# W1's last row subtracted on GpSimd instead of VectorE in a cross-attention and expert-layer kernel

## The edit

The eight subtractions move from VectorE's program to GpSimd's. Experts 0 and 1 stand between the two parts of the key bias selects, experts 2 to 5 after the second part and ahead of the first scatter, expert 6 after the first four scatters of the first group, and expert 7 after its other four. Operands, shapes and the signal given are the same.

```diff
-        LESS_LAST = {2: {2: (0,), 16: (1,), 17: (2,), 21: (3,)}, 3: {3: (4,), 5: (5,), 7: (6,), 9: (7,)}}
...
         def gpsimd(eng):
...
+            def less_last(e_):
+
+                if e_ % H == 0:
+                    eng.wait_ge(ld_w1[e_ // H], 16 * (1 + H))
+                eng.tensor_tensor(cols(w1f, e_)[0:D - 1, :], cols(w1f, e_)[0:D - 1, :], w1_last[e_][0:D - 1, :],
+                                  ALU.subtract).then_inc(s_w1x, 1)
+
             for n in range(2):
+                if n == 1:
+                    less_last(0)
+                    less_last(1)
                 c, first = (FIRST, 0) if n == 0 else (TILES - FIRST, FIRST)
                 from_act(eng, f"key_bias{n}")
                 for b in range(c // 2):
...
                 t.then_inc(s_sel, 1)
+            for e_ in range(2, E - 2):
+                less_last(e_)
...
                         if g < GROUPS - 1 or k == 0:
                             payload_out(g, k, i)
+                    if g == 0:
+                        less_last(E - 2 + k)
...
-            def w_less_last(e_):
-                if e_ % H == 0:
-                    eng.wait_ge(ld_w1[e_ // H], 16 * (1 + H))
-                eng.tensor_tensor(cols(w1f, e_)[0:D - 1, :], cols(w1f, e_)[0:D - 1, :], w1_last[e_][0:D - 1, :],
-                                  ALU.subtract).then_inc(s_w1x, 1)
-
...
             def weights(n, place):
-                for e_ in LESS_LAST.get(n, {}).get(place, ()):
-                    w_less_last(e_)
                 for c in CENTRE.get(n, {}).get(place, ()):
                     w_centred(c)
```

## What the kernel has to compute

```python
def ffn(x, Wr, br, W1, b1, g1, be1, W2, b2, g2, be2):   # E = 8, K = 2, D = 128, F = 512
    xt = x.reshape(-1, D)
    p = softmax(xt @ Wr + br)
    probs, idx = top_k(p, K)
    probs = probs / probs.sum(axis=-1, keepdims=True)
    h = einsum('td,edf->etf', xt, W1) + b1[:, None, :]
    h = layernorm(relu(h), g1, be1)
    y = einsum('etf,efd->etd', h, W2) + b2[:, None, :]
    y = layernorm(relu(y), g2, be2)
    gate = (one_hot(idx, E) * probs[..., None]).sum(axis=1)
    return einsum('te,etd->td', gate, y)

x = x + xattn(ctx, ctx, layernorm(x), ...)     # x: (16, 256, 128), ctx: (16, 64, 128)
x = x + ffn(layernorm(x), ...)
```

## Baseline

| What | Value |
| --- | --- |
| median of 3 runs | 327.03 us |
| lowest, highest | 326.63, 328.52 us |
| the profiled execution's own time | 326.95 us |
| its span in the profile | 325.3 us |
| TensorE matmul busy | 259.9 us (80%) |
| VectorE busy | 232.6 us (72%) |
| ScalarE busy | 212.0 us (65%) |
| GpSimd busy | 190.2 us (58%) |
| mean granted TensorE clock | 0.892 |

### One profiled run, no edit

One profiled execution on the slowest core, in us unless ns is written; L12 is line 12 of the kernel. 1 busy time (PEld: TensorE's weight loads), 2 busy tenths in 40 slices (PEclk: granted clock), 3 DMA queues, 4 the chain that ended last, 5 costly groups with the idle time before them and its releaser, 6 DMA issues.

```text
span 325.3 us, 10282 instructions
## 1 busy us (share of the span) xinstructions
PE 259.9 (80%) x2960; PEld 206.0 (63%) x2960; DVE 232.6 (72%) x1091; ACT 212.0 (65%) x795; POOL 190.2 (58%) x300
## 2 busy tenths in 40 slices
PE   3998947899385737549977789998888888989995
PEld 3455835556273714229866688898787878879631
DVE  1688738443476384668776678898798888989975
ACT  2458435728282738726776678798698888989830
POOL 9403727572717172739466667677766666767660
PEclk9998569569859595958999999999999999999998
DMA  6993851211311311334331232233221685541337
GB/s 187 345 298 115 257 191 49 66 59 41 119 39 57 105 50 51 91 73 126 75 75 46 59 69 56 62 67 71 53 67 34 183 139 127 133 116 37 100 120 243
DMA packets 48676, 34.56 MB, mean 106 GB/s; under 512 B 26871, under 2 KB 42743, under 8 KB 48620
## 3 DMA queue, kind: packets, MB, share of 16 engines
q1 hardware_dynamic: 38972, 22.80, 26.2%
q0 software_dynamic: 6592, 9.00, 9.8%
q10 hardware_dynamic: 3056, 2.11, 2.1%
HBM read 15.11 MB, written 12.02 MB: 83 GB/s over the span
## 4 chain that ended last, share of the span: by engine, by line
PE 35%; ACT 20%; issue 17%; another core or an unknown queue 16%; DVE 9%; DMA 1%; DVEq 1%; ACTq 1%
PE bank L721 22%; PE bank L725 11%; ACT rh L1353 3%; ACT xt L1204 2%; ACT cxT L1376 2%; ACT ex L1181 2%; ACT vv L1365 2%; DVE kq L1894 1%; ACT rg L1388 1%; DVE vo L1901 1%; DMA wr<-in_L_ffn_Wr 1%; ACT square_mask L1360 1%; DVE cx L1931 1%; PE bank L778 1%
## 5 line engine op out<-in xcount | busy, mean ns | idle before, releaser
L667 POOL DMA_INDIRECT slot_rows<-pay,pos x64 | 65.1, 1018 | 62.2 <-DVE pay L1765 45.1
L679 POOL DMA_INDIRECT answers<-vo,words_of x71 | 70.6, 994 | 44.4 <-ACT vo L1395 31.7
L1353 ACT ACTIVATE rh<-bank 128x512 f16<-128x512 f32 x71 | 41.6, 586 | 27.0 <-remote 19.5
L721 PE MATMUL bank<-kb_room,w1h 128*128 128x128 f16 x568 | 57.1, 222 | 1.2 <-issue 1.0
L725 PE MATMUL bank<-w2h,rh 128*128 x284 | 51.7, 220 | 2.6 <-ACT rh L1353 2.3
L721 PE MATMUL bank<-kb_room,w1l 128*128 128x128 f16 x284 | 52.6, 222 | 0.5 <-issue 0.5
L725 PE MATMUL bank<-rh 128*128 128x129 f16 x284 | 51.7, 220 | 0.5 <-issue 0.5
L725 PE MATMUL bank<-w2l,rh 128*128 x284 | 51.6, 220 | 0.0
L725 PE MATMUL bank<-w2h,kq 128*128 x284 | 40.8, 222 | 13.1 <-DVE kq L1894 7.3
L1894 DVE SCALAR_TENSOR_TENSOR kq<-bank,rh 128x512 f16<-128x512 f32 x71 | 47.9, 675 | 0.5 <-ACT rh L1353 0.4
L1901 DVE CUSTOM_DVE_ANT_0 vo<-bank,square_mask 128x257 f32<-128x257 f32 x71 | 29.9, 421 | 24.3 <-ACT square_mask L1360 22.5
(11 more groups left out here) (259 smaller groups left out, 645.5 us busy)
## 6 DMA issues: line engine op xcount, KB each, us to landing
x_tok<-in_x SPq DMA_DIRECT2D x8, 256.0 KB, 7.3
w1f<-in_L_ffn_W SPq DMA_DIRECT2D x2, 1024.0 KB, 9.4
pay<-pay SPq DMA_DIRECT2D x8, 256.0 KB
w1f<-answers SPq DMA_DIRECT2D x8, 256.0 KB
w2f<-answers SPq DMA_DIRECT2D x8, 256.0 KB, 3.3
kb_room<-slot_rows SPq DMA_TRANSPOSE x71
words_of<-slot_rows POOLq DMA_DIRECT2D x71, 1.0 KB
answers<-vo,words_of POOLq DMA_INDIRECT x71
```

The lines of the kernel that those rows point to most:

```text
L667: eng.indirect_dma_start(slot_words, bass.IndirectOffsetOnAxis(ap=pos[:, g % 2, k, i:i + 1], axis=0), pay[g % 2][:, k, i, :].bitcast(U32), ...
L679: eng.indirect_dma_start(answers, bass.IndirectOffsetOnAxis(ap=words_of[:, j % NW, 0:1], axis=0), z[j % NZ], None).then_inc(s_ans[j % NZ], 16)
L721: return eng.matmul(dst, lhsT, rhs, start=start, stop=stop)
L1353: eng.activation(rh_all(j), psH[j % 3][:, :].rearrange("p (c n) -> p c n", c=FC), ACT.Relu).then_inc(s_rh, 1)
```

## A guess before measuring

The prediction took a chain of latencies through TensorE, ScalarE and VectorE, not a full engine, as the bound. It summed -0.75 + 0.4 to about -0.4 us, giving 326.6 us, 8 times in 10 between 324.2 and 328.8 us.

## Measured

The edit cost 3.4% of the run time.

The changed kernel takes 338.09 us in the median, the kernel before 327.78 us in the same comparison: a ratio of 1.0339, 95% interval 1.0294 to 1.0384. It is slower by about 11 us (9.6 to 12.6 us by that interval). The profiled execution took 338.21 us with a span of 336.5 us.

The account below looks back on a forecast made before the run.

Parts of the forecast that it names:

- The price to VectorE: Small VectorE operations from 28 us to the payload releasing the W2 loads: up to 0.9 us lost, counted as 0.4 us.
- GpSimd's idle time: Room on GpSimd before its selects (10.89 us) and from 27.8 to 33.2 us; four 1.0 us subtractions end at about 32 us.
- The gain: Eight operations, 5.5 us in all, taken off VectorE; 0.5 to 1 us was to reach the end.
- ScalarE's wait in the third pass: ScalarE idle 2.57 us up to 55.8 us, hiding most of about 2 us from VectorE's four operations there.
- The way to the other side: GpSimd's subtractions slow VectorE by the full 0.9 us, delaying W2 loads and growing ScalarE's long wait: about 329 us.
- ScalarE's long wait in the second pass: ScalarE idle 5.63 us up to 45.0 us for an unnamed queue; could move along and grow if W2 loads came late.

## Review

### Why the prediction was wrong

The main cause, outright: GpSimd ran four subtractions in a row, each of which reads two inputs from SBUF, and an addition of VectorE with two SBUF inputs that had come up as they began waited for all four of them, 5.86 us instead of 0.21 us, on the path that leads to the first payload and to everything behind it. This accounts for about half of the loss of about 11 us. The other half goes with taking the subtractions off VectorE and putting them into GpSimd's queue of scatters; that it is lost without the long hold is shown, and how is shown only in part.

**The price to VectorE: the term that was mis-sized.** The prediction read, from small operations that took 0.21 us beside GpSimd's selects and 0.16 us without them, that VectorE would lose at most 0.9 us. It lost 5.65 us (5.86 less 0.21) in one operation. Beside the selects, of 0.25 us each, VectorE finished one small operation about every 0.25 us; beside four operations of 1.24 us in a row it finished none. A rate read beside short operations was carried over to long ones. With four subtractions of spare data added in that place and nothing moved, the addition took 5.84 us and the kernel 1.0212 times as long (1.0105 to 1.0320); with four memsets as long it took 0.21 us and the ratio was 0.9989. With VectorE held by its own spare work for 5.22 us there, the kernel took 333.25 us against 328.03 us.

The Trainium skill (SBUF — State Buffer, "Who interferes with whom") states that a VectorE instruction with two SBUF inputs contends with a GpSimd instruction that reads SBUF, not with one that only writes, and that the loser fully blocks. The trace agrees on who is held, 5.84 us beside reads and 0.21 us beside memsets. In length it goes further than one instruction, since the addition waited for the end of the fourth, and in the records the addition starts 0.9 us ahead of the operations that hold it.

**GpSimd's idle time was not free.** The prediction counted 5.4 us of idle GpSimd ahead of the first scatter and estimated 1.0 us for a subtraction. It took 1.27 us, a smaller miss: the four ended at 32.8 us, still ahead of 33.2 us, where the first scatter used to start. What the idle time did not show is that VectorE would be held while GpSimd filled it. The Trainium skill (GPSIMD Engine Reference, "Engine selection") rates an elementwise operation with two inputs about twice as slow as on VectorE; the rows agree with 1.27 us against 0.68 us.

**The gain was given the wrong sign.** The prediction held that taking 5.5 us off VectorE would bring 0.5 to 1 us, with most of it hidden behind ScalarE's wait in the third pass. That VectorE's four operations there ended ahead of that wait was read rightly, but the wait is short only in kernels that have such operations there. With all eight subtractions on GpSimd and six of them set apart, so that no operation of VectorE was held for 5 us, the kernel still took 333.28 us, 5.3 us more than before, with ScalarE's copy 7 us behind the transposes that feed it (2.6 us before). Four subtractions without purpose put back on VectorE in that pass brought the copy back to 2.3 us and the time to 330.81 us; four operations of the same length with one input left it at 6.9 us and 333.50 us. The subtractions stretched GpSimd's scatters (from 0.96 to as much as 1.44 us), and in all eight kernels the copy comes 0.8 to 2.6 us behind the transposes where scatters are stretched in that pass, and 6.8 to 7.2 us where they are not.

**How the two halves add up.** VectorE's lateness alone cost 5.2 us (1.9 to 8.3 us by its interval), and the moved work without the long hold 5.3 us (1.2 to 9.5 us). The sum is close to the measured 11 us, but with intervals so wide that shows no more than that neither part is small. Nor are they the same two parts as in the changed kernel: with the subtractions set apart, each of the six held an operation of VectorE for 1.4 to 1.8 us, about 8.7 us in all beyond their usual lengths. Of the second half, about 2.7 us hang on what VectorE does in the third pass (333.50 less 330.81). The rest was not isolated: it may be scatters that stand behind GpSimd's own subtractions, 2.1 us late at the end of the second group, or the short holds.

**The way to the other side was half seen.** The prediction named GpSimd slowing VectorE as the strongest way to a slower kernel, but with 0.9 us and through the loads of W2 and ScalarE's long wait in the second pass. The loads did go later, at 38.45 us against 32.85 us, but that wait vanished: the copy at its end started right behind the operation before it.

What stays open is why ScalarE's copy is late at all: its producer, TensorE's transposes, is recorded as finished 6.8 us before it, and the profile names no releaser. In the changed kernel the copies of three groups in a row start 1.7 to 2.2 us after the last scatter of the batch then running (62.37 to 64.11 us, 79.32 to 81.52 us, 98.29 to 100.1 us), the second of them right behind transposes that were late themselves. But with the subtractions set apart the late copy started at 59.46 us, just ahead of the batch's last scatter at 59.53 us, so it does not always wait for the end of the scatters. A late copy goes with unstretched scatters in every trace of the third pass; the mechanism between GpSimd and TensorE was not tested.

### What to carry to other kernels

An idle stretch of GpSimd beside a busy VectorE is not free room for operations that read SBUF: price such work by the longest unbroken row of it, in full, on the first VectorE operation with two SBUF inputs that meets it. Setting the operations apart shortens each hold, but does not remove it: here a single one still held VectorE for up to 2.0 us. Before moving an operation off an engine because it lies beside a wait, look at what else changed its length while it ran; here three stretched scatters in the rows of before were the sign that the subtractions did more than their own work. An idle gap with no releaser named is a reason to widen the range.

### What the hardware showed unexpectedly

- A waiting VectorE operation did not get its turn between four GpSimd subtractions in a row (5.84 and 5.86 us in two kernels). Single subtractions between scatters held it for up to 2.0 us, a one-input `TENSOR_SCALAR` among the operations held (1.68 us).
- A one-input `TENSOR_SCALAR` of VectorE, 128x24, took 1.96 us beside GpSimd memsets, up to the end of the last, after two-input operations ahead of it had taken their usual 0.18 to 0.43 us.
- GpSimd's indirect scatters took up to 1.44 us instead of 0.96 us beside VectorE operations with two SBUF inputs, and kept 0.96 us beside one-input statistics of the same length.
- Four spare operations of 0.69 us on VectorE left a kernel 2.7 us faster when they were subtractions with two inputs than when they were statistics with one.
